# The delta stage's VectorE program, with its statistics, scalings and two evictions at other steps

## The diff under test

VectorE's program is reordered. The statistics of the tile to be normalised (`bn_stats` on `rtile`) go from step 4 to step 13 of the iteration before (the first tile's stay at step 4), those of the finished tile (`tail`) from step 5 to step 0. The block of scalings at step 9 is spread over steps 9 (the two layer norms), 10 and 11 (the four scalings of `on`, two each) and 12 (`cq`). The copy of v out of `pbt` and the masked eviction of q-k go from step 2 to step 3, behind the transposed block `Pt`. On TensorE the gate's transposes at step 3 go behind the projection, and GpSimd's `v1` at step 12 waits for ScalarE's roots instead of `cq`.

```diff
--- before.py
+++ after.py
@@ -798,10 +798,12 @@
                         prep(s, tp)
                     if ts is not None and s != 13:
                         scan(s, ts)
-                    if tz is not None:
+                    if tz is not None and s != 3:
                         gate(s, tz)
                     if fb is not None:
                         fill(s, fb)
+                    if tz is not None and s == 3:
+                        gate(s, tz)
                     if tl is not None:
                         norm(s, tl)
                     if tp is not None and s == 2:
@@ -1366,12 +1368,6 @@
                         i = v.scalar_tensor_tensor(N_s[:, hs], b4[:, hs], bcol[t % 2][:, h:h + 1], sumk,
                                                    ALU.mult, ALU.mult)
                     i.then_inc(S["b4r"], 1)
-                    v.wait_ge(S["tw"], TU["v", t])
-
-                    v.wait_ge(S["pv"], t)
-                    v.tensor_copy(v_tm[:, :], pbt[:, :]).then_inc(S["tr"], 1)
-                    v.wait_ge(S["b5w"], u5("QK", t))
-                    v.tensor_tensor(H4(aT[t % 2][:, :]), H4(b5[:, :]), allH(upm), ALU.mult).then_inc(S["b5r"], 1)
                 elif s == 3:
                     v.wait_ge(S["b4r"], u4("G", t))
                     for q in range(4):
@@ -1380,6 +1376,11 @@
                     i.then_inc(S["csd"], 1)
                     v.wait_ge(S["csd"], t + 1)
                     v.transpose(Pt[:, :], Pp).then_inc(S["cDt"], 1)
+                    v.wait_ge(S["tw"], TU["v", t])
+                    v.wait_ge(S["pv"], t)
+                    v.tensor_copy(v_tm[:, :], pbt[:, :]).then_inc(S["tr"], 1)
+                    v.wait_ge(S["b5w"], u5("QK", t))
+                    v.tensor_tensor(H4(aT[t % 2][:, :]), H4(b5[:, :]), allH(upm), ALU.mult).then_inc(S["b5r"], 1)
                 elif s == 4:
                     v.wait_ge(S["b4w"], u4("P2", t))
                     v.wait_ge(S["pD"], t + 1)
@@ -1460,32 +1461,46 @@
                     r = held(t)[:, 512 * n:512 * (n + 1)]
                     v.tensor_tensor(r, r, two(n)[:, :], ALU.add).then_inc(freed(n), 1)
 
-            def scales(n, tl, tp, ts, tg):
-                v.wait_ge(S["csdv"], n)
-                if tl is not None:
-                    v.reciprocal(csd[:, 0:1], csd[:, 0:1]).then_inc(S["dv"], d.up())
-                    v.wait_ge(S["dv"], d.n)
-                    v.scalar_tensor_tensor(csd[:, 1:2], cmv[:, 0:1], -1.0, csd[:, 0:1],
-                                           ALU.mult, ALU.mult).then_inc(S["clr"], 1)
-                if tg is not None:
-                    v.reciprocal(tsd[:, 0:1], tsd[:, 0:1]).then_inc(S["dv"], d.up())
-                    v.wait_ge(S["dv"], d.n)
-                    v.scalar_tensor_tensor(tsd[:, 1:2], tmv[:, 0:1], -1.0, tsd[:, 0:1],
-                                           ALU.mult, ALU.mult).then_inc(S["cgs"], 1)
-                if ts is not None:
-                    v.reciprocal(rro[:, :], rro[:, :]).then_inc(S["dv"], d.up())
-                    v.wait_ge(S["dv"], d.n)
-                    if ts > 0:
-                        v.wait_ge(S["tw"], TU["o", ts - 1])
-                    for h in range(NH):
+            def scales(s, n, tl, tp, ts, tg):
+                if s == 9:
+                    v.wait_ge(S["csdv"], n)
+                    if tl is not None:
+                        i = v.reciprocal(csd[:, 0:1], csd[:, 0:1])
+                    if tg is not None:
+                        i = v.reciprocal(tsd[:, 0:1], tsd[:, 0:1])
+                    if tl is not None or tg is not None:
+                        i.then_inc(S["dv"], d.up())
+                        v.wait_ge(S["dv"], d.n)
+                    if tl is not None:
+                        v.scalar_tensor_tensor(csd[:, 1:2], cmv[:, 0:1], -1.0, csd[:, 0:1],
+                                               ALU.mult, ALU.mult).then_inc(S["clr"], 1)
+                    if tg is not None:
+                        v.scalar_tensor_tensor(tsd[:, 1:2], tmv[:, 0:1], -1.0, tsd[:, 0:1],
+                                               ALU.mult, ALU.mult).then_inc(S["cgs"], 1)
+                elif s in (10, 11) and ts is not None:
+                    if s == 10:
+                        v.reciprocal(rro[:, :], rro[:, :]).then_inc(S["dv"], d.up())
+                        v.wait_ge(S["dv"], d.n)
+                        if ts > 0:
+                            v.wait_ge(S["tw"], TU["o", ts - 1])
+                    for h in (0, 1) if s == 10 else (2, 3):
                         i = v.tensor_scalar(on[:, 256 * h:256 * (h + 1)], o4[:, 256 * h:256 * (h + 1)], rro[:, h:h + 1],
                                             None, ALU.mult)
-                    i.then_inc(S["con"], 1)
-                if tp is not None:
+                    if s == 11:
+                        i.then_inc(S["con"], 1)
+                elif s == 12 and tp is not None:
                     o12 = 12 * (tp % 2) + 8
                     v.reciprocal(nq[:, :], nq[:, :]).then_inc(S["dv"], d.up())
                     v.wait_ge(S["dv"], d.n)
                     v.tensor_tensor(cq[tp % 2][:, :], nq[:, :], og[tp // 2 % 3][:, o12:o12 + 4], ALU.mult).then_inc(S["cq2"], 1)
+
+            def rows(t):
+                v.wait_ge(S["cld"], 16 * (t + 1))
+                for m in range(2):
+                    j = v.bn_stats(cst6[:, 6 * m:6 * m + 6], rtile[:, 512 * m:512 * (m + 1)])
+                j.then_inc(S["dv"], d.up())
+                v.wait_ge(S["dv"], d.n)
+                v.bn_aggr(cmv[:, :], cst6[:, :]).then_inc(S["cst"], 1)
 
             def gate(s, t):
                 if s == 6:
@@ -1522,24 +1537,21 @@
                         elect(1, pb[0])
                     if tz is not None:
                         gate(s, tz)
+                    if s == 0 and tg is not None:
+                        tail(tg)
                     if tp is not None:
                         cprep(s, tp)
+                    if s == 4 and tl == 0:
+                        rows(0)
+                    if s == 13 and tl is not None and tl + 1 < NT:
+                        rows(tl + 1)
                     if ts is not None:
                         cscan(s, ts)
                     if fb is not None:
                         cfill(s, fb)
-                    if s == 4 and tl is not None:
-                        v.wait_ge(S["cld"], 16 * (tl + 1))
-                        for m in range(2):
-                            j = v.bn_stats(cst6[:, 6 * m:6 * m + 6], rtile[:, 512 * m:512 * (m + 1)])
-                        j.then_inc(S["dv"], d.up())
-                        v.wait_ge(S["dv"], d.n)
-                        v.bn_aggr(cmv[:, :], cst6[:, :]).then_inc(S["cst"], 1)
-                    if s == 5 and tg is not None:
-                        tail(tg)
-                    if s == 9 and i < 20:
-                        nr += 1
-                        scales(nr, tl, tp, ts, tg)
+                    if 9 <= s <= 12 and i < 20:
+                        nr += s == 9
+                        scales(s, nr, tl, tp, ts, tg)
                     if s == 11 and tl is not None:
                         v.wait_ge(S["tw"], TU["x", tl])
                         o = 128 * (tl % 2)
@@ -1737,7 +1749,7 @@
                         pool.wait_ge(freed(h), nth_of(f"S{h}", ts))
                         pool.tensor_copy(S_b[h][:, :], S_f[h][:, :]).then_inc(S["pS"], 1)
                     if tp is not None and s == 12:
-                        pool.wait_ge(S["cq2"], tp + 1)
+                        pool.wait_ge(S["csdv"], i + 3)
                         if tp >= 1:
 
                             pool.wait_ge(filled(1), nth_of("u1", tp - 1))
```

## What the kernel has to compute

```python
x = x + _forward(_layernorm(x), Wq, Wk, Wv, Wb, Wdec, Wmix, mix_bias, convs, onorm_w, Wo)

def _forward(hs, ...):
    q, k, v = (silu(causal_conv4(hs @ W.T, w_conv)) for each)      # 4 heads of 256
    beta, gamma = sigmoid(hs @ Wb.T), sigmoid(hs @ Wdec.T)
    # delta rule, q and k with unit norm; chunks c: T = (I + strict_lower(beta k k^T))^-1
    #   u_new = T v - T k S;  o = q S + incl_lower(q k^T) u_new;  S += k^T u_new
    o_d = delta_rule(q, k, v, beta)
    ema = running mean of v with decay gamma, along the tokens
    mix = sigmoid(hs @ Wmix.T + mix_bias)
    o = (1 - mix) * o_d + mix * ema
    o = o * rsqrt(mean(o * o) + EPS_RMS) * onorm_w                 # per head
    return o.reshape(b, l, 1024) @ Wo.T
```

## Where the time went without the edit

| What | Value |
|---|---|
| median of 3 runs | 2240.83 us |
| the profiled execution, time | 2237.24 us |
| its span, slowest core (7) | 2235.7 us |
| spans of all cores | 2168.0 to 2235.7 us |
| PE busy over the span | 1833.1 us (82%) |
| DVE busy | 873.9 us (39%) |
| ACT busy | 690.7 us (31%) |
| POOL busy | 792.3 us (35%) |
| PE busy, 1000 to 1100 us (inside the delta stage) | 89.00 of 100 us |
| DVE busy, same stretch | 64.75 of 100 us |
| ACT busy, same stretch | 59.39 of 100 us |
| PE idle before L628, for A1, in the iteration of 1030 us | 2.22 us |
| PE idle before step 7's L547, for CZP, same iteration | 0.65 us |
| PE starts L638 (needs Q) / L708 (transposes of `on`), same iteration | 1037.04 / 1038.60 us |
| DVE's evictions of C1 (L1419 to L1422), same iteration | 1035.09 to 1036.36 us |
| `bn_stats` pairs on DVE, steps 4 and 5, same iteration | 1.27 us each |
| DVE idle before step 13's L1461 / step 1's L1354 | 2.84 / 2.02 us |

### Its profile

One profiled execution on the slowest core, in us unless ns is written; L12 is line 12 of the kernel. 1 busy time (PEld: TensorE's weight loads), 2 busy tenths in 40 slices (PEclk: granted clock), 3 DMA queues, 4 the chain that ended last, 5 costly groups with the idle time before them and its releaser, 6 DMA issues.

```text
span 2235.7 us, 59839 instructions; the slowest of 8 cores (2168.0 to 2235.7 us)
## 1 busy us (share of the span) xinstructions
PE 1833.1 (82%) x23774; PEld 1332.3 (60%) x23774; DVE 873.9 (39%) x2452; ACT 690.7 (31%) x1759; POOL 792.3 (35%) x957
## 2 busy tenths in 40 slices
PE   1327899999999948889898898662598999999997
PEld 1225677777767636666666666441466776776664
DVE  4661222222222234666667656556121222222221
ACT  4421112112211125566655655441111121211111
POOL 0012445545455312322223323312233444443442
PEclk9658999999999979999999989775798999999999
DMA  8489733333357320011111101433998332332222
GB/s 210 101 190 227 137 59 54 52 56 54 59 105 124 58 52 21 31 59 45 38 65 35 59 35 45 94 83 74 194 203 169 55 54 49 54 50 53 49 44 39
DMA packets 86704, 180.71 MB, mean 81 GB/s; under 512 B 50032, under 2 KB 51328, under 8 KB 83104
## 3 DMA queue, kind: packets, MB, share of 16 engines
q0 software_dynamic: 69616, 125.11, 32.3%
q1 hardware_dynamic: 16816, 51.77, 6.8%
HBM read 1314.12 MB, written 66.58 MB: 618 GB/s over the span
## 4 chain that ended last, share of the span: by engine, by line
PE 64%; DVE 13%; DMA 10%; issue 8%; ACT 3%; POOL 1%; DVEq 1%; SPq 0%; POOLq 0%; another core or an unknown queue 0%; ACTq 0%
PE pb L510 22%; PE cv L486 12%; PE pb L486 11%; PE pb L738 4%; DMA out<-mix,ix 3%; DMA wA<-w2f,ix 2%; PE pbt L718 2%; PE pbt L469 1%; DMA mix<-woT 1%; PE pb L718 1%; DMA wB<-x 1%; DMA wB<-w1f,ix 1%; PE cv L755 1%; PE pb L547 1%; DMA wA<-w1f,ix 1%
## 5 line engine op out<-in xcount | busy, mean ns | idle before, releaser
L510 PE MATMUL pb<-wB,mix 128*128 128x512 bf16 x1472 | 325.7, 379 | 0.0
L863 ACT ACTIVATE mix<-pb,gy 128x512 f32<-128x512 f32 x78 | 53.7, 688 | 662.8 <-PE pb L510 662.8
L1303 DVE TENSOR_SCALAR mix<-pb,gy 128x512 f32<-128x512 f32 x78 | 58.6, 751 | 485.0 <-PE pb L510 485.0
L510 PEld LDWEIGHTS pb<-wB,mix 128*128 128x128 bf16 x1472 | 140.1, 98 | 173.5 <-issue 10.5
L510 PE MATMUL pb<-wA,mix 128*128 128x512 bf16 x1024 | 226.7, 379 | 1.7 <-DMA wA<-w2f,ix 1.7
L738 PE MATMUL pb<-CxTc,wA 128*128 128x256 bf16 x1536 | 202.6, 277 | 13.6 <-DVE Cpad L1514 13.4
L486 PE MATMUL cv<-mix,wB 128*128 128x128 bf16 x2944 | 183.0, 221 | 21.1 <-issue 17.3
L1316 DVE TENSOR_SCALAR mix<-cv,b1c 128x128 bf16<-128x128 f32 x312 | 87.9, 344 | 274.3 <-PE cv L486 253.8
L486 PEld LDWEIGHTS cv<-mix,wB 128*128 128x128 bf16 x2944 | 170.5, 99 | 27.8 <-issue 26.0
L486 PE MATMUL pb<-mix,wB 128*128 128x128 bf16 x2944 | 182.0, 221 | 0.0
L486 PEld LDWEIGHTS pb<-mix,wB 128*128 128x128 bf16 x2944 | 172.8, 99 | 11.1 <-issue 0.7
(11 more groups left out here) (366 smaller groups left out, 2964.6 us busy)
## 6 DMA issues: line engine op xcount, KB each, us to landing
Crtile<-out SPq DMA_DIRECT2D x17, 512.0 KB, 3.5
wB<-x SPq DMA_DIRECT2D x8, 1024.0 KB, 21.3
out<-wB SPq DMA_DIRECT2D x4, 2048.0 KB, 21.3
Crr<-out SPq DMA_DIRECT2D x13, 512.0 KB, 3.8
out<-Crr SPq DMA_DIRECT2D x13, 512.0 KB, 2.7
xn_d<-mix SPq DMA_DIRECT2D x16, 256.0 KB, 5.2
xn_d<-Cx3n SPq DMA_DIRECT2D x16, 256.0 KB, 2.1
mix<-wvT POOLq DMA_DIRECT2D x1, 2048.0 KB, 16.7
```

The source lines that it names most:

```text
L510: i = pe.matmul(pb[4 + m][:, :], hT[k % 2][:, (8 * p + c) * 128:(8 * p + c + 1) * 128], w2[:, c * D + m * 512:c * D + (m + 1) * 512], star ...
L863: act.activation(ysb[k % NY][:, 0:512], pb[4][:, :], AF.Copy, scale=pcol[:, j:j + 1]).then_inc(S["yevA"], 1)
L1303: v.tensor_scalar(ysb[k % NY][:, 512:1024], pb[5][:, :], pcol[:, j:j + 1], None, ALU.mult).then_inc(S["yevV"], 1)
```

## Expected

TensorE was taken to set the delta stage's pace; 0.5 us and 0.65 us made 1.15 us over 13 full iterations, 15 us, with partial ones 18 us off 2240.8: 2222 us, range 2198 to 2241.

## Timing with the edit

Run time went up by 0.73%.

The changed kernel took 2249.29 us (median of 24 runs, 2239.28 to 2379.12), the kernel before 2236.55 us (24 runs, 2217.36 to 2421.34). The ratio is 1.0073, 95% interval 1.0052 to 1.0093: slower by about 0.7%, some 16 us. The profiled execution's spans are 2190.7 to 2239.9 us, against 2168.0 to 2235.7 us. (Slow runs, as the changed kernel's of 2339.32 us, in which the granted clock was 0.83 to 0.84 on the cores of one die and 0.91 on those of the other, are in the medians, but not in the ratios, and not among the single times given for an experiment.)

The account below looks back on a forecast made before the run.

Parts of the forecast that it names:

- the wait for A1: Delta stage, L628: with the scalings spread, A1's eviction starts at about 1031 and L628 loses about 1.8 of 2.2 us waiting.
- the wait for CZP: Delta stage: the statistics, 1.27 + 1.27 us, move to stretches where VectorE sat idle, freeing 0.65 us before CZP.
- ScalarE's copies and the C1 evictions take most of the gain back: Step after A1: ScalarE's chain to 1034.92, then 1.4 us of C1 evictions to 1036.4 do not move, taking back most of 1.8 us.
- 0.5 us per iteration remain at the end of that stretch: L638 could start at 1036.5 instead of 1037.04; xTc's copy comes at about 1039, near L708's start; 0.5 us counted.
- the dip of the clock: Granted clock of 0.58 in 1034 to 1041, after the 2.2 us wait; expected to remain, since the wait moves to L638.
- What it would bring if it went: If the clock dip went, 7 x 0.42 = 2.9 us per iteration, some 38 us in all, would come on top.
- The size of the gain, clock aside: 0.5 us at L638 plus 0.65 us at CZP: 1.15 us per iteration, 15 us over 13 full iterations.
- The way to the other side: Waits at L638, L708 put low clock over L718: up to 3.8 us per tile, about 2275 us; slower by over 2%: 0.04.

## Review

### Why the prediction was wrong

The prediction was 2222 us, 18 us faster; the change made the kernel about 16 us slower (2249.29 us, ratio 1.0073). The main cause is TensorE's clock behind two new waits: it stood at half rate (0.50) for 7.6 us per iteration of the delta stage, where it was 4.6 us before, and now over the output projection. It comes from the spread scalings. With matmuls whose results nobody reads put into these waits, and nothing else altered, the half-rate stretches were gone: the granted clock over 1000 to 1400 us went from 0.90 to 1.00, the iteration from 42.07 to 40.17 us, and the ratio to the kernel before, each in its own series, from 1.0073 to 0.9969 (0.9948 to 0.9990). So it is the idle time in these waits that brings the low clock here. With the scalings alone put back as one block at step 9 the iteration was 40.32 us; with the spread alone in the old kernel it was 42.73 us, against 41.23 us before.

In what follows L620 is a matmul of step 10, L628 the matmul that needs A1, L638 the one that needs the evictions of C1, L708 the transposes of `on`, which need the copy of xTc, and L718 the output projection, in two halves.

- **That the wait for A1 would go: right.** The prediction had the eviction of A1 move ahead of the scalings of `on`, and the 26.5 us of waits for it in 550 us of the stage are gone.
- **That the statistics would free the wait for CZP: right.** Its 7.6 us are gone. The term, 0.65 us per iteration, was about right for the iteration read (from the scan into MT to L620 it took 20.73 us, where it had taken 21.24; over ten iterations 20.83 and 21.55). With the scalings as a block and all other moves kept, the whole iteration fell by 0.91 us, from 41.23 to 40.32.
- **That ScalarE's copies and the C1 evictions take most of the gain back: right.** Taken from L620, L638 came after 7.01 us in the changed kernel (1036.65 to 1043.66) and 7.64 us before (1029.40 to 1037.04), a gain of 0.63 us where 0.5 was forecast. L708 came after 9.63 us instead of 9.20, as forecast at about where it had been.
- **That 0.5 us per iteration remain at the end of that stretch, with the dip of the clock unchanged: wrong.** This is the step that failed. By the prediction's own reading the copy of xTc would come near where L708 started before, so the 0.5 us counted at L638 had nowhere to stay: L708 came 0.43 us later. And the dip did not stay as it was. That it comes with the wait was right: with 18 unread matmuls in the wait at L628 the old kernel's half-rate time fell from 4.6 to 1.2 us per iteration, and with 32 in those at L638 and L708 the changed kernel's from 7.6 us to none. What it would bring if it went was overestimated: 2.9 us per iteration and some 38 us in all were counted, from 0.58 over 7 us; the run of the old kernel with the wait filled gave 0.5 us per iteration and no measurable time. Before, TensorE stood once, for 2.2 us, and the clock was at half rate mostly for 3.5 to 4 us, over a convolution, transposes and small matmuls. That cost little, as the same run shows (clock 0.99 instead of 0.96, ratio 0.9992, 0.9967 to 1.0016). After, it stood twice, 2.45 and 1.66 us, and the half rate lasted about 7 us or more in 14 of 15 stretches and reached the output projection: the first half took 2.97 us in the iteration read and 3.57 us in the one before it, against 1.89 for the second half at a clock of 1.00. The next scan into MT came 20.97 us after L620 instead of 19.69: 1.28 us lost, against 0.5 us gained before it. In the kernel with the added matmuls L638 and L708 came as late as in the changed kernel, at 7.02 and 9.63 us, so what those matmuls won back, 1.9 us per iteration, is the clock's.
- **The size of the gain, clock aside, was about half of the forecast.** With unread matmuls in the waits of both kernels, which left 1.2 us per iteration at half rate in the old one and none in the changed one, the iterations were 40.74 and 40.17 us: 0.57 us for the whole change where 1.15 was counted.
- **The way to the other side** was named, new waits at L638 and L708 that put the low clock over the projection, but at up to 3.8 us per tile and with a small chance. It is what happened, at 0.83 us per iteration net (42.07 against 41.23) or 13 us over the stage, since the half-rate stretch took in mostly the first of the two projection halves (37.6 us busy against 26.2 in 550 us; the second half 23.1 against 22.7). The 3.8 us were an estimate that both halves take twice their 1.9 us; the first half that was read at half rate took 3.57 us, 1.7 more than the second at full rate.
- **Why the dip was misread:** it was taken from one iteration, which had 7 us of it, and carried as 7 us in every one; most others had half. So the forecast left no room for it to grow, and did not ask what would lie under it once the wait had moved.

Open: why the half rate lasts longer behind waits at L638 than behind one at L628. With all four scalings of `on` at step 10, the wait at L708 falls from 15.8 to 6.5 us in 550 us and the stretches still last about 7 us or more in 12 of 14, so the second wait is not needed for them. That kernel's iteration is 41.06 us, 1.0 us less than with the second pair of `on` ahead of xTc; how much of it is the shorter delay itself and how much less of the projection at half rate, no run separates.

### What to carry to other kernels

Before taking a wait of TensorE away, look for where it will wait next, and what runs behind that point: here small matmuls in slack could bear a half-rate clock (0.5 us of the iteration came back with the wait filled), a projection on the path could not (1.9 us came back). Work that an idle engine could do should go into that idle time as a whole, not in halves on both sides of it: VectorE had 3.09 us free between the evictions of A1 and C1, and the half put behind it delayed TensorE. Read the clock over many iterations before a sum treats it as given.

### What the runs showed that I had not expected

- Added matmuls made the kernel faster: 32 more per iteration, some 3.8 us of TensorE time, and the iteration fell by 1.9 us.
- The same remedy in the kernel before lifted the clock from 0.96 to 0.99 and took 0.5 us off the iteration, but left the kernel's time where it was (0.9992, 0.9967 to 1.0016): here the low clock cost most, 1.9 us per iteration, where it lay over the output projection.
- The moved statistics, v's copy and the gate's transposes together gave 0.91 us per iteration, nearly twice what the one iteration read had shown.
